# A fused block on one core: the last three token tiles and the passage to the experts as a program of their own

### What is the reference?

```python
x = x + _L0_xattn_ref(_layernorm(x), ctx_1024, W, b)
#   relu(softmax(p @ (q @ W.T + b).T) @ q @ W.T + b)
x = x + _L0_attn_ref(_layernorm(x), Wq, Wk, fc1_w, fc1_b, fc2_w, fc2_b)
#   rope on bf16 q and k, exp of causal scores, row sums, then relu(o @ fc1.T + b) @ fc2.T + b
x = x + _L0_ffn_ref(_layernorm(x), Wg, bg, W1, b1, W2, b2)
#   idx = argmax(x @ Wg + bg); the first 128 tokens of an expert are kept
#   out = gate * (relu(x @ W1[idx] + b1) @ W2[idx] + b2), zero for tokens past the capacity
```

### What does the change do?

The pipeline of steps now ends one tile earlier, and the last cross-attention step and the two drain steps of every engine become one straight program, `last_tiles`, for tiles 13, 14 and 15 (`a`, `b`, `last`). In it, the last tile's output projection stands ahead of the key projection of tile 14, its bias is added by a matmul with one row, and its values stay scaled by 64 until its row is formed. The last tile's normalised values are transposed in two halves, in two PSUM banks. The logits of tiles 14 and 15 are made from f32 rows that are not normalised, and centred and scaled afterwards. ScalarE splits the first three expert chunks earlier, VectorE one of them. Two memsets go to GpSimd, and the dummy matmuls have new places and counts. The core of the diff:

```diff
-RESTS = ((9, 2, 0, 0, 4, 4, 0), (4, 2, 18, 6, 5, 38, 3))
+RESTS_LAST = (2, 3, 3, 2, 2, 4, 2, 3, 10, 16, 3)
...
-            for i in range(-1, TILES + 2):
-                step(i, i // 2, i % 2, i < TILES - 2, i < TILES - 1, 0 <= i < TILES, 1 <= i <= TILES, i >= 2)
+            for i in range(-1, TILES - 1):
+                step(i, i // 2, i % 2, i < TILES - 2, 0 <= i, 1 <= i, i >= 2)
...
+            sp.wait_ge(x1_done, TILES - 1)
+            sp.dma_start(x_res[:], x[(TILES - 1) * P:TILES * P, :]).then_inc(x_res_in, 16)
...
+            def last_tiles():
...
+                def raw_logits(t, rows_t):
+                    pe.wait_ge(x3_hi, t + 1)
+                    pe.wait_ge(logits_done, t)
+                    for c in range(C):
+                        mm = pe.matmul(scores_ps[:, RT:RT + E], rows_t[:, cols(c)], wg_raw[:, c, :],
+                                       start=(c == 0), stop=(c == C - 1))
+                    mm.then_inc(logits_mm, 1)
...
+                pe.wait_ge(x2_lo, b + 1)
+                pe.wait_ge(pos_done, a)
+                project(q_ps, W_Q, (0, 1))
+                pe.wait_ge(att_scaled, last + 1)
+                transpose4(tr_a, att).then_inc(att_tr, 1)
+                project(q_ps, W_Q, (2, 3)).then_inc(q_done, 1)
+                pe.wait_ge(fills_set, 4)
+                pe.wait_ge(x2_done, a + 1)
+                pe.matmul(of_ps[:, :], ws_row, b_full[0:1, :], start=True, stop=False)
+                pe.wait_ge(att_lo, last + 1)
+                for c in range(C):
+                    mm = three(of_ps[:, :], both(att_t, c, A), both(W_O, c, A), False, c == C - 1)
+                mm.then_inc(out_done, 1)
+                pe.wait_ge(masked_done, a + 1)
+                project(k_ps, W_K, (0, 1))
+                pe.wait_ge(ln_hat[2], a + 1)
+                transpose4(tr_a, probs).then_inc(x3_tr, 1)
+                project(k_ps, W_K, (2, 3)).then_inc(k_done, 1)
+                for c in range(C):
+                    mm = pe.matmul(scores_ps[:, 0:E], minus_ones, wg_raw[:, c, :], start=(c == 0), stop=(c == C - 1))
+                mm.then_inc(wg_summed, 1)
...
+                keep_clock(next(rests), ua_ps)
...
+                project(q_ps, W_Q, (0, 1, 2))
+                pe.wait_ge(roped, b + 1)
+                self_scores(tr_b)
+                project(q_ps, W_Q, (3,)).then_inc(q_done, 1)
+                pe.wait_ge(k_cast, b + 1)
+                project(k_ps, W_K, (0, 1)).then_inc(k_half, 1)
+                h1(b)
+                project(ua_ps, W_K, (2, 3)).then_inc(k_done, 1)
+                pe.wait_ge(x3_lo, a + 1)
+                for c in range(C):
+                    mm = three(scores_ps[:, RT:RT + E], both(x3_t, c, A), both(wg_split, c, A), c == 0, c == C - 1)
+                mm.then_inc(logits_mm, 1)
+                pe.wait_ge(inner_split, 4 * (b + 1))
+                pe.wait_ge(x1_done, last + 1)
+                pe.matmul(of_ps[:, :], inner_parts[:], fc2_parts[:], start=True, stop=True).then_inc(fc2_done, 1)
+                keep_clock(next(rests), tr_b)
+                pe.wait_ge(roped, last + 1)
+                pe.wait_ge(k_cast, last + 1)
+                self_scores(k_ps)
+                keep_clock(next(rests), tr_b)
+                pe.wait_ge(x2_done, b + 1)
+                transpose4(tr_a, row[:, 0, 0:D]).then_inc(x3_tr, 1)
+                pe.wait_ge(q_cast, last + 1)
+                prefix(a)
+                h1(last)
+                keep_clock(next(rests), tr_b)
+                raw_logits(b, att)
+                pe.wait_ge(inner_done, last + 1)
+                pe.matmul(of_ps[:, :], inner[32:49, :], fc2[32:49, :], start=True, stop=True).then_inc(fc2_done, 1)
+                keep_clock(next(rests), tr_b)
+                pe.wait_ge(x2_done, last + 1)
+                pe.wait_ge(x3_hi, b + 1)
+                transpose4(tr_a, x_ahead).then_inc(x3_tr, 1)
+                keep_clock(next(rests), tr_b)
+                prefix(b)
+                keep_clock(next(rests), tr_b)
+                raw_logits(last, u_t[:, :, :].rearrange("p c n -> p (c n)"))
+                keep_clock(next(rests), tr_b)
+                prefix(last)
+                keep_clock(next(rests), tr_b)
+
+            last_tiles()
...
+            def last_tiles():
...
+                act.activation(att[:], ua_ps[:, :], ACT.Copy, scale=rden).then_inc(att_scaled, 1)
+                hi(flat(att_t, 0), tr_a[:, :], att_tr, last + 1, att_hi)
+                act.wait_ge(pt_tr, last + 1)
+                normalise(2, a, row[:, 1, 0:D], row[:, 1, D:D + 2], probs)
+                act.wait_ge(roped, a + 1)
+                hi(qk[:, 0, :], q_ps[:, :], q_done, b + 1, q_cast, scale=1.0 / WS)
+                chunk_high(0, SPLIT[1])
...
+                def centre_logits(t, moments):
+                    n = t - b
+                    dve.wait_ge(logits_mm, t + 1)
+                    dve.wait_ge(ln_mv[2], t + 1)
+                    dve.scalar_tensor_tensor(out=px_prod[:], in0=wg_sum, scalar=moments[:, 0:1],
+                                             in1=scores_ps[:, RT:RT + E], op0=ALU.mult, op1=ALU.add).then_inc(centred, 1)
+                    dve.wait_ge(centred, n + 1)
+                    dve.wait_ge(ln_step[2], RSQRT_STEPS * (t + 1))
+                    dve.scalar_tensor_tensor(out=logits[:], in0=px_prod[:], scalar=moments[:, 1:2],
+                                             in1=bg_full[:], op0=ALU.mult, op1=ALU.add).then_inc(logits_done, 1)
...
+                place(a - 1, 0, row[:, 0])
+                split_inner(a)
+                lo(flat(x2_t, 1), tr_b[:, :], flat(x2_t, 0), x2_hi, b + 1, x2_lo)
+                dve.wait_ge(fc2_done, a + 1)
+                dve.wait_ge(scattered[1], 16 * (a // 2))
+                dve.wait_ge(base_out[1], 16 * (a // 2))
+                dve.tensor_tensor(row[:, 1, 0:D], of_ps[:, :], x1[:, 1], ALU.add).then_inc(x2_done, 1)
+                dve.wait_ge(x2_done, a + 1)
+                norm_stats(2, a, row[:, 1, 0:D], row[:, 1, D:D + 2])
+                chunk_low(0, SPLIT[0])
+                lo(flat(att_t, 1), tr_a[:, :], flat(att_t, 0), att_hi, last + 1, att_lo)
...
+                dve.wait_ge(out_done, last + 1)
+                dve.wait_ge(x_scaled, 1)
+                dve.scalar_tensor_tensor(out=x1[:, 1], in0=of_ps[:, :], scalar=0.0, in1=x_res[:],
+                                         op0=ALU.max, op1=ALU.add).then_inc(x1_done, 1)
+                dve.wait_ge(x1_done, last + 1)
+                norm_stats(1, last, x1[:, 1], mv[:, 1])
...
+                for n in (low_half, high_half):
+                    dve.tensor_scalar(hat[:, n], x1[:, 1, n], mv[:, 1, 0:1], mv[:, 1, 1:2], ALU.subtract, ALU.mult
+                                      ).then_inc(ln_hat[1], 1)
...
+                for n, (at, ps) in enumerate(((low_half, tr_b), (high_half, scores_ps))):
+                    lo(flat(x2_t, 1)[:, at], ps[:, at], flat(x2_t, 0)[:, at], x2_hi, last + 1 + n, x2_lo)
...
+                lo(flat(x3_t, 1), tr_a[:, :], flat(x3_t, 0), x3_hi, a + 1, x3_lo)
+                mask_scores(b, tr_b)
...
+                dve.wait_ge(fc2_done, b + 1)
...
+                dve.tensor_tensor(row[:, 0, 0:D], of_ps[:, :], x1[:, 0], ALU.add).then_inc(x2_done, 1)
+                mask_scores(last, k_ps)
...
+                choose(a, row[:, 1])
+                dve.wait_ge(ln_step[2], RSQRT_STEPS * (a + 1))
+                dve.wait_ge(ln_mv[2], b + 1)
+                rstd_guess(dve, 2, b, row[:, 0, D:D + 2])
+                rstd_newton(dve, 2, b)
+                place(a, 1, row[:, 1])
+                rstd_cubic(dve, 2, b, row[:, 0, D:D + 2])
+
+                dve.wait_ge(fc2_done, last + 1)
+                dve.wait_ge(p_tr, TILES)
+                dve.scalar_tensor_tensor(out=row_last[:, 0:D], in0=x1[:, 1], scalar=1.0 / WS, in1=of_ps[:, :],
+                                         op0=ALU.mult, op1=ALU.add).then_inc(x2_done, 1)
+                centre_logits(b, row[:, 0, D:D + 2])
+                choose(b, row[:, 0])
+                dve.wait_ge(x2_done, last + 1)
+                norm_stats(2, last, row_last[:, 0:D], row_last[:, D:D + 2])
+                dve.wait_ge(ln_mv[2], last + 1)
+                rstd_guess(dve, 2, last, row_last[:, D:D + 2])
+                rstd_newton(dve, 2, last)
+                place(b, 0, row[:, 0])
+                rstd_cubic(dve, 2, last, row_last[:, D:D + 2])
+                centre_logits(last, row_last[:, D:D + 2])
+                choose(last, row_last)
+                dve.wait_ge(scattered[1], 16 * (last // 2))
+                place(last, 1, row_last)
+                dve.wait_ge(last_issued, 1)
+                chunk_low(0, SPLIT[1])
+                chunk_low(0, SPLIT[2])
...
-                    dve.memset(b2_raw, 0.0).then_inc(b2_zero, 1)
-                    dve.memset(e_index, 0.0).then_inc(e_idx, 1)
-                    for kk in SPLIT[1:4]:
-                        chunk_low(0, kk)
...
```

(152 more changed lines are left out.)

242 lines of the change are left out of this document (169 added, 73 removed).

### What does the profiler show before the change?

How to read it: one execution, slowest core, us unless ns; L and a number is a source line. 1 busy time by engine, 2 the same in 40 slices (tenths; PEclk the granted TensorE clock), 3 DMA queues, 4 the chain that set the end, 5 groups by cost and what they waited for, 6 DMA issues and landing times.

```text
span 806.1 us, 19497 instructions
## 1 busy us (share of the span) xinstructions
PE 764.1 (95%) x7747; PEld 513.2 (64%) x7763; DVE 559.9 (69%) x1251; ACT 393.2 (49%) x648; POOL 147.1 (18%) x377
## 2 busy tenths in 40 slices
PE   6998999999999999988789999999999999999994
PEld 4556665666566665655547777766677776667772
DVE  4476667766666667666779777757777977777780
ACT  3434333343344333334327766456766676676660
POOL 1254332233233332111110000010111111011110
PEclk9999999999999999999999999999999999999998
DMA  8999866666667666755249999959999999999920
GB/s 324 400 414 415 303 227 213 253 231 204 231 244 253 215 215 208 298 203 202 90 156 366 369 392 380 379 178 361 371 371 374 381 385 368 391 365 371 376 101 13
DMA packets 45910, 233.60 MB, mean 290 GB/s; under 512 B 9028, under 2 KB 9284, under 8 KB 21264
## 3 DMA queue, kind: packets, MB, share of 16 engines
q1 hardware_dynamic: 38848, 216.04, 71.5%
q0 software_dynamic: 5120, 13.16, 4.2%
q10 hardware_dynamic: 1872, 3.41, 1.1%
HBM read 219.44 MB, written 16.84 MB: 293 GB/s over the span
## 4 chain that ended last, share of the span: by engine, by line
PE 82%; DVE 7%; DMA 5%; ACT 2%; issue 2%; POOL 1%; another core or an unknown queue 0%; SPq 0%; DVEq 0%; POOLq 0%; ACTq 0%
PE out_fc_ps L722 14%; PE u_att_ps L628 7%; PE q_routing_ps L505 6%; PE scores_ps L535 6%; PE q_routing_ps L506 5%; PE q_routing_ps L507 5%; PE out_fc_ps L505 5%; PE out_fc_ps L507 5%; PE out_fc_ps L506 5%; PE k_self_scores_ps L507 4%; PE k_self_scores_ps L506 4%; PE k_self_scores_ps L505 4%; DMA x_to_add<-x 3%; PE transposes_a_ps L514 2%; PE transposes_b_ps L514 2%
## 5 line engine op out<-in xcount | busy, mean ns | idle before, releaser
L900 DVE SCALAR_TENSOR_TENSOR ions_then_split_chunks<-raw_weights,ions_then_split_chunks 128x2048 f16<-128x2048 f32 x64 | 145.2, 2286 | 54.7 <-ACT ions_then_split_chunks L857 54.3
L857 ACT ACTIVATE ions_then_split_chunks<-raw_weights 128x2048 f16<-128x2048 f32 x64 | 120.3, 1935 | 0.0
L505 PE MATMUL q_routing_ps<-ctions_then_expert_tiles,ions_then_split_chunks 128*128 128x128 f16 x512 | 88.1, 220 | 0.2 <-DVE ctions_then_expert_tiles L898 0.2
L506 PE MATMUL q_routing_ps<-ctions_then_expert_tiles,ions_then_split_chunks 128*128 128x128 f16 x512 | 88.1, 220 | 0.0
L507 PE MATMUL q_routing_ps<-ctions_then_expert_tiles,ions_then_split_chunks 128*128 128x128 f16 x512 | 88.1, 220 | 0.0
L1270 POOL DMA_INDIRECT out<-ctions_then_expert_tiles x16 | 28.6, 1786 | 276.5 <-DVE ctions_then_expert_tiles L1194 220.1
L900 DVE SCALAR_TENSOR_TENSOR text_then_split_chunks<-ntext_then_raw_weights,text_then_split_chunks 128x2048 f16<-128x2048 f32 x32 | 72.8, 2287 | 7.1 <-ACT text_then_split_chunks L857 7.1
L876 ACT ACTIVATE ctions_then_expert_tiles<-q_routing_ps,ctions_then_expert_tiles 128x128 f32<-128x128 f32 x128 | 37.3, 397 | 75.4 <-PE q_routing_ps L507 75.4
L876 ACT ACTIVATE ctions_then_expert_tiles<-k_self_scores_ps,ctions_then_expert_tiles 128x128 f32<-128x128 f32 x128 | 36.8, 382 | 52.8 <-PE k_self_scores_ps L507 52.8
L857 ACT ACTIVATE text_then_split_chunks<-ntext_then_raw_weights 128x2048 f16<-128x2048 f32 x32 | 61.3, 1934 | 0.0
L722 PE MATMUL out_fc_ps<-ntext_then_raw_weights,ctions_then_expert_tiles 128*128 128x512 f32 x128 | 56.3, 592 | 0.0
(11 more groups left out here) (222 smaller groups left out, 2167.1 us busy)
## 6 DMA issues: line engine op xcount, KB each, us to landing
raw_weights<-w SPq DMA_DIRECT2D x64, 1024.0 KB, 7.2
ntext_then_raw_weights<-w SPq DMA_DIRECT2D x48, 1024.0 KB, 7.3
ntext_then_raw_weights<-ctx_tr SPq DMA_DIRECT2D x16, 1024.0 KB, 7.0
ntext_then_raw_weights<-ctx SPq DMA_DIRECT2D x16, 1024.0 KB, 9.0
text_then_split_chunks<-ctx_tr SPq DMA_DIRECT2D x16, 1024.0 KB, 7.1
text_then_split_chunks<-ctx SPq DMA_DIRECT2D x16, 1024.0 KB, 8.6
text_then_split_chunks<-w SPq DMA_DIRECT2D x16, 1024.0 KB, 9.9
x_to_add<-x SPq DMA_DIRECT2D x17, 256.0 KB, 2.6
```

Of the source, the lines that this page charges most:

```text
L505: pe.matmul(out_ps, left[0], right[0], start=first, stop=False)
L506: pe.matmul(out_ps, left[0], right[1], start=False, stop=False)
L857: act.activation(w_split[kk][:, 0], raw[kk], ACT.Copy, scale=WS).then_inc(w_hi[kk], 1)
L900: dve.scalar_tensor_tensor(out=dst, in0=src, scalar=scale, in1=high, op0=ALU.mult, op1=ALU.subtract).then_inc(done, 1)
```

### How long did it take before?

| what | before |
|---|---|
| median of 3 runs (lowest to highest) | 811.43 us (811.23 to 813.32) |
| the profiled execution's own time | 808.12 us |
| its span in the trace | 806.1 us |
| TensorE busy, share of the span | 764.1 us, 95% |
| VectorE busy | 559.9 us, 69% |
| ScalarE busy | 393.2 us, 49% |
| bytes moved, mean rate | 233.60 MB, 290 GB/s |

### What was predicted before the run?

Between the last tile's scores and the first expert matmul, cross-engine chains, not TensorE, were taken as the bound; 7 + 1 + 2.5 - 1.2 = about 9.3 us off 811.4 gave 802 us, range 798 to 807.

### Faster or slower?

The edit saved 0.61% of the run time.

The changed kernel takes 806.57 us (median of 5 runs, 802.27 to 808.33) against 811.43 us before (5 runs, 810.27 to 814.48): a ratio of 0.9939, 95% interval 0.9916 to 0.9962. It is faster by 4.9 us. The two profiled executions do not show this difference as they stand (808.12 us before, 808.04 after, spans 806.1 and 805.9 us): in the one after, the last tile's scores began at 358.29 us instead of 352.99, behind a part of the program that the change leaves as it was. These 5.3 us arise early: the scores of the second tile start at 34.20 and 34.11 us, those of the fifth at 103.81 and 109.11, and from there on tiles follow each other every 22.7 us in both. The profiled execution before is also faster than all five timed ones.

What follows compares the result with a forecast made beforehand.

Steps and rivals of the forecast that it cites:

- second term: From the last query projection to the last scatter, 24.1 us before: raw rows for the logits shorten the chain, only 1 us won.
- strongest way to the other side: VectorE's in-order stream stalls, the last prefix waits behind low-clock dummies: scatter 3 us later, 814 us; chance of slower 0.07.
- the first: Last tile's scores to query projection: output projection issued earlier, one VectorE pass fewer, work moved back; start 7 us earlier.
- third term: Last scatter to first expert matmul, 11.2 us before: a chunk split (2.2 us) and a memset leave; about 2.5 us go.
- 1 to 1.5 us that were to be given back: At the experts' start: only 3 dummies instead of 38 follow the last prefix, TensorE idles, slower start costs 1 to 1.5 us.

### Why was the prediction right in its direction and its gain nearly twice the measured one?

The forecast was 802 us, a gain of 9.3 us; measured were 806.57 us, a gain of 4.9 (ratio 0.9939, interval 0.9916 to 0.9962). The time lies inside the range of 798 to 807, but only 0.4 us from its upper edge, and single executions of the changed kernel ran from 802.27 to 808.33 us: that it fell inside is in part luck.

**The main cause of the gain** is the last tile's output projection, which now runs ahead of the other tile's key projection. The forecast gave 7 us for all that brings the last query projection nearer to the last tile's scores. The two traces show 6.73 (32.39 to 25.66 us): 3.47 ahead of the sum that forms the tile's values from this output (23.28 to 19.81 us behind the scores), and 3.26 from this sum to the query projection (9.11 to 5.85 us). With the projection alone put back behind the key projection, the sum came 24.26 us behind the scores, the whole stretch grew to 30.60 us, the way from the scores to the first expert from 61.70 to 67.10 us (67.70 in the kernel before), and the kernel took 812.5 us, no faster than the kernel before (ratio 1.0002, 0.9984 to 1.0020). So without this order nothing of the gain is left. The shorter way behind the sum is not its doing, as it was still 6.34 us in that run. The forecast had named for it one VectorE pass less and three pieces of VectorE work moved back; this fits the chains, but no run undid it alone. This term was right.

**The step that failed** is the second term: that from the last query projection to the last scatter 1 us would be won. The stretch was 3.17 us longer, 27.27 instead of 24.10. The forecast named the 26 dummy matmuls, whose results nobody reads, ahead of the last prefix (the matmuls that count the earlier tokens of each expert, from which the last tile's tokens get their slots), but in its sum it gave them no price. Only its strongest way to the other side had them, at the low clock, with a scatter 3 us later. In this stretch that is the mechanism and the size that came; the 814 us that it gave did not, as the first and the third term were won. For the clock the forecast had a mean of 0.94 over 10 us of the kernel before; in that trace it is 0.50 from 385.38 to 387.38 us. The changed kernel's trace shows both at work together: after TensorE had been busy for only 2.86 and 2.37 of 4 us the granted clock fell from 1.00 to 0.50, and the last logits and the last prefix stood behind 10 and 16 dummies, the ten taking 3.17 us; VectorE idled 1.78 and 1.76 us for them. With the 26 dummies left out the stretch fell to 24.04 us and the kernel took 804.09 us, although the clock stayed at 0.50 (ratio 0.9903, 0.9877 to 0.9928, which overlaps that of the changed kernel); with ten more dummies further ahead the clock held at 1.00, the stretch was 24.64 us and the kernel took 802.36 us (0.9887, 0.9871 to 0.9904). So the loss is the dummies on the path, made longer by the clock. With either of the two gone alone, the stretch is about as long as before. No run was without both: in the one meant for it, with the ten more ahead and twelve fewer behind, the clock fell all the same, and the stretch was 24.34 us. Whether the 1 us would have come is not shown.

What fixes the moment of the clock's fall is not shown either. That it came behind waits of TensorE is how the changed kernel's trace reads. But in the two runs with ten more dummies in these waits TensorE was busy for about 3.7 of every 4 us, behind the same instructions, and the clock held in one and fell in the other, so that the same ten dummies further back took 2.17 and 3.21 us. The Trainium skill, page "TensorE: Matmul & The Clock Gate", section "Part 1: The HAM clock gate (the "warmup" mystery)", says that "the default state is throttled, and activity releases the throttle"; the traces agree as far as the first expert matmuls, behind 7 us without a matmul, start 0.11 us apart and later ones 0.06. The same section warns that the number of slow matmuls at a start varies from run to run of one kernel. The two runs show the like for a fall.

**The third term**, 2.5 us less between the last scatter and the first expert, was right: 2.44 us (11.21 to 8.77). With a third chunk split put back there it was 10.96 us, so a split costs its full 2.2 us there. The 1 to 1.5 us that were to be given back by an expert start at a lower clock did not come in that size: from the first expert to the end the trace shows 0.50 us more, and with the clock at 0.50 all the way from 396 us on, the last scatter to the first expert still took 8.77 us. This part of the sum was about 0.7 us too pessimistic.

Added up: -6.73 + 3.17 - 2.44 + 0.50 = -5.50 us in the traces, within the interval of the timed gain (3.1 to 6.8 us). Of the 3.8 us between this and the forecast's 9.3, the second term alone is 4.2, and the end's 0.7 goes the other way. The 5.3 us by which the profiled run's last scores began later belong to the start of the kernel: in six traces of the changed kernel and its variants they began between 354.5 and 358.3 us behind the same instructions, and what sets that stays open.

### What carries over to other kernels?

A filler matmul is free only in a real wait: ahead of an instruction that something waits for, it is work on the path (26 left out, 3.2 us won), and at half clock it is twice as long (three in 1.28 us, 16 in 3.46 us). Look in the chain of waits for lines of theirs. To place fillers behind the last instruction that is waited for follows from this, but no run here tried it. In a drain between stages, find the one product that the slowest chain of small steps starts from, and issue it ahead of everything that has slack; then price the tail of that chain on its own, as moving its start says nothing about its length (6.7 us nearer here, and the tail 3.2 us longer).

### What did the runs show of the hardware?

A chunk split on VectorE holds up GpSimd. In the kernel after, in order of time, for VectorE and GpSimd:

```profile
370.50 2.26 DVE L1085 SCALAR_TENSOR_TENSOR ions_then_split_chunks<-raw_weights,ions_then_split_chunks 128x2048 f16<-128x2048 f32 x1
...
370.69 2.13 POOL L373 TENSOR_SCALAR newton<-rows_for_slots 128x1 f32<-128x1 f32 x1 [3.27 <-DVE rows_for_slots L1094]
```

An operation on one value per partition, 0.18 us in the kernel before, takes 2.13 us and ends with the split; so it does in all five variants, with 2.13 us each time. The Trainium skill, page "SBUF — State Buffer", section "SBUF: two separate sides", says that VectorE and GpSimd share a pair of ports as an exclusive lock, which a VectorE operation with two SBUF inputs that starts first holds for its whole length against a GpSimd operation that reads SBUF; the trace agrees, 2.13 us against 0.18, with the split's start at 370.50 and the operation's at 370.69. Here this chain goes on over ScalarE to the last tile's sum at 378.10, so the split is on the path; what moving it away would give, no run shows.
